# Where the stride of a transposition is paid: on the router's silu stores or on the logits' moving reads

## The chip, the cores and the metric

The kernel runs on one core of a Trainium2 chip. The metric is the device time of one execution in microseconds; before the change it is 195.95 us (median of three runs, 195.76 to 196.84).

## The reference

One block with two halves on x of 4 x 1024 x 128, all in fp32. The first half is a modulated layer norm and a state-space mixer; the second a modulated layer norm and a mixture of experts in which each expert picks its tokens:

```
h = layernorm(x) * (1 + cb) + sb
router_logits = silu(h @ router_w1) @ router_w2           # 1024 tokens x 16 experts, each batch
expert_probs  = softmax(router_logits over the tokens)
expert_weights, token_indices = top_k(expert_probs, 32)   # each expert's best tokens
out = x + gb * combine(expert outputs, weights, indices)
```

The change touches the silu and the product with router_w2.

## The kernel before

Each engine has its own program; semaphores tie them. A batch of 1024 tokens is held as 128 chunks (c) of 8 steps (j), token = 8 c + j; a "unit" is one of the eight halves of a batch (four of its steps, 512 tokens). `norm_rows` and `sum_rows` hold the normalised rows and the running sums in memory.

The second half's opening is a pipeline over the eight units, written out in the loops `for n in range(UNITS + 4)` of TensorE and `for n in range(1, UNITS + 4)` of ScalarE. For unit k: TensorE adds the scan's states into the bank (L973, `states_out`), VectorE gates it (L1306), TensorE projects (L987, `project`), VectorE adds the rows (L1318) and takes moments (L1321 to L1327), GpSimd forms the power (L411, L413), ScalarE normalises (L537, `third_norm`), TensorE transposes (L947, `normalised`), ScalarE modulates (L674), TensorE multiplies by router_w1 (L959, `router`), and ScalarE applies the silu (L682, `router_silu`). The eighth unit is normalised and modulated by VectorE instead (L1335, L1341). The columns of the router's product come in the order (j, c). In the first five units all router products share one PSUM bank, so a product waits for the silu of the one before (`routed_ready`).

The silus' results are `routed`, which lies in the memory of `xs` (the profile calls it xs): 1024 fp32 values in each of 128 partitions for each of four batches, 4 KB a batch. `logits()` multiplies it by router_w2 (16 experts, padded to 32 columns by zeros so that the first and the second half of a batch land in different rows of one result): for both halves and four batches one product with a stationary operand of 32 columns and 512 moving columns. The four batches take the four groups of 32 rows in the result. TensorE then runs eight products whose result nobody reads (`keep_busy`, L761).

VectorE searches the 32 largest logits of each row in four rounds (L1359, L1363, L1364), forms the tokens' numbers (L1366), merges the two halves through TensorE (L1010, L1018) and writes `slot_row` (L1384). GpSimd gathers the picked rows by it (L494); experts (L1109, L1074) and the scatter back (L1090) follow, and VectorE's sums (L1465) go out by DMA. The search reads its row of logits in token order, since its indices are token numbers.

Further names in the rows: L822 and L826 are the first two products of the scan over chunks (`scan_product`); L822's moving operand is `y1v[:, :, :, i]` and L826's `y2v[:, :, :, i]`, every eighth fp32 value of a row. L891 is the scan's input product. L629 is ScalarE's copy of the first half's products out of PSUM, L573 (`seed`) its silu into PSUM.

Of the kernel before, what the change touches and what calls it, by code (L numbers as in the profile page):

```python
# [21 lines left out]
ACT = mybir.ActivationFunctionType  # L22

P = 128
STEPS = 8
# [19 lines left out]
def adaln_block(nc, x, vectors, w_mod, w_in_t, w_in_x, w_out_t, a_pair, c_m, b_m_t, router_w1,  # L45
                router_w2, w1, w2, w3, out):
    B, L, D = x.shape
    CH = L // STEPS
# [7 lines left out]
    HALF = STEPS // 2  # L56
    W = HALF * CH
# [17 lines left out]
    with ExitStack() as ctx:  # L75
# [77 lines left out]
        routed = xs[:, :, :, :].rearrange("p b j d -> p b (j d)")  # L153
# [9 lines left out]
        CH2 = CH // 2  # L163
# [113 lines left out]
        sc_bank, out_bank, tr3_bank, router_bank = bank[2:6], bank[6:8], bank[0], bank[1]  # L277
        router_bank = [router_bank] * (UNITS - 3) + [sc_bank[0], sc_bank[1], sc_bank[2]]
# [253 lines left out]
        def _(act):  # L532
# [85 lines left out]
            for b in range(B):  # L618
# [18 lines left out]
                for k in range(2 * M):  # L637

                    hf, m = k // M, k % M
# [37 lines left out]
            def router_silu(k):  # L677
                b, hf = k // 2, k % 2
                act.wait_ge(router_mm, k + 1)
                act.wait_ge(base_ready, 2 * (b + 1))  # L680
                in_token_order = routed[:, b].rearrange("p (c j) -> p j c", j=STEPS)
                act.activation(in_token_order[:, hf * HALF:(hf + 1) * HALF, :],  # L682
                               router_bank[k][:, :].rearrange("p (j c) -> p j c", c=CH), ACT.Silu
                               ).then_inc(routed_ready, 1)


            for n in range(1, UNITS + 4):
                if n + 1 < UNITS:
                    seed(n + 1)
                if 0 <= n - 2 < UNITS - 1:  # L690
                    third_norm(n - 2)
                if 0 <= n - 3 < UNITS - 1:
                    second_modulation(n - 3)
                if n >= 4:
                    router_silu(n - 4)
# [61 lines left out]
        def _(pe):  # L757
# [94 lines left out]
            for b in range(B):  # L852
# [49 lines left out]
                for k in range(2 * M):  # L902
                    hf, m = k // M, k % M
# [21 lines left out]
            def logits():  # L925

                for h in range(2):
                    for b in range(B):
                        ins = pe.matmul(logit_bank[32 * b:32 * b + 32, :], r2[:, h, :],
                                        routed[:, b, h * (L // 2):(h + 1) * (L // 2)],  # L930
                                        start=(h == 0), stop=(h == 1))
                return ins

# [69 lines left out]
            pe.wait_ge(in_r2, 32)  # L1003
            pe.wait_ge(routed_ready, UNITS)
            logits().then_inc(logits_mm, 1)
            keep_busy(ffn_bank[1], W, W, W, W, W, W, W, W)

# [495 lines left out]
```

## Time and profile before

| | |
|---|---|
| median of three runs | 195.95 us |
| the profiled execution | 196.51 us, its span 194.7 us |
| mean granted TensorE clock | 0.989 of full speed |
| TensorE busy (matmul) | 166.9 us, 86% of the span |
| VectorE busy | 146.0 us, 75% |
| ScalarE busy | 116.6 us, 60% |
| GpSimd busy | 103.6 us, 53% |

A share of busy time is a mean over stages that have different limits; it does not say what an instruction on that engine is worth. That is read from the stage where the instruction stands: which engine waits there, and for whom. Each matmul in fp32 stands as two records in the trace.

### The profile page before, as it was taken

The page shows a single profiled execution, that of the slowest core. Times are in us where ns is not written, and L with a number is a line of the kernel's source. Part 1 is how long each engine was busy: PE and PEld are TensorE (multiplying, and loading weights), DVE is VectorE, ACT ScalarE, POOL GpSimd, SP SyncE. Part 2 cuts the span into 40 slices and gives each one's busy share as a digit, 9 for nine tenths or more (in the row PEclk, how much of TensorE's full clock was granted, in tenths as well). Part 3 has the DMA queues.
Part 4 walks back from the last instruction along what each step waited for, and adds up shares of the span by engine and source line. Part 5 has one row for each costly group of instructions (what it writes and reads, how often), then busy time and mean ns, then how long its engine had stood idle before and what let it go on. Part 6 is the DMA issues. An engine that isn't in the chain of part 4 may idle for free.

```text
span 194.7 us, 4030 instructions
## 1 busy us (share of the span) xinstructions
PE 166.9 (86%) x1388; PEld 117.2 (60%) x1388; DVE 146.0 (75%) x438; ACT 116.6 (60%) x267; POOL 103.6 (53%) x109
## 2 busy tenths in 40 slices
PE   0688899699799899998989996797786898989794
PEld 0364464464564576587867882143444897889793
DVE  2899969999999679969999985698695634142073
ACT  3186989999979954460689989540432553443200
POOL 5387999819604000393999892000678873573400
PEclk9996999999999999999999999999999999999999
DMA  5978820000000000000322352400126378517656
GB/s 119 380 234 256 268 65 0 0 0 0 0 3 2 0 0 0 5 2 0 111 108 108 113 190 80 162 0 0 30 54 198 100 173 234 129 17 214 221 213 221
DMA packets 15076, 19.51 MB, mean 100 GB/s; under 512 B 2512, under 2 KB 9936, under 8 KB 15056
## 3 DMA queue, kind: packets, MB, share of 16 engines
q1 hardware_dynamic: 13968, 17.94, 28.2%
q0 software_dynamic: 1088, 1.31, 3.6%
q8 instruction: 11, 0.18, 0.4%
q14 instruction: 9, 0.07, 0.1%
HBM read 12.69 MB, written 6.55 MB: 99 GB/s over the span
## 4 chain that ended last, share of the span: by engine, by line
PE 32%; DVE 23%; POOL 15%; issue 14%; ACT 9%; DMA 5%; SPq 0%; POOLq 0%; DVEq 0%; ACTq 0%
DVE conv L1193 14%; PE bank L1090 8%; POOL gate_z L494 8%; PE bank L987 4%; POOL rstd L411 4%; ACT xn L537 3%; ACT xhat L537 3%; PE bank L1109 3%; PE bank L876 2%; DVE st L1167 2%; PE bank L973 2%; PE bank L904 2%; DMA xs<-in_x 2%; PE bank L1074 2%; DMA gate_z<-norm_rows,slot_row 2%
## 5 line engine op out<-in xcount | busy, mean ns | idle before, releaser
L1193 DVE SCALAR_TENSOR_TENSOR conv<-u,vec,conv 128x127 f32<-128x127 f32 (+5 forms) x48 | 42.7, 935 | 1.6 <-ACT conv L630 1.1
L411 POOL TENSOR_TENSOR rstd<-var,minus_half 128x8 f32<-128x8 f32 (+1 forms) x16 | 21.8, 1364 | 22.1 <-DVE var L1175 16.7
L494 POOL DMA_INDIRECT gate_z<-norm_rows,slot_row x16 | 16.9, 1057 | 22.1 <-DVE slot_row L1384 17.6
L761 PE MATMUL bank<-win_t,ident 128*128 128x128 f32 (+1 forms) x86 | 26.8, 445 | 0.0
L761 PEld LDWEIGHTS bank<-win_t,ident 128*128 128x128 f32 x86 | 13.4, 198 | 9.2 <-issue 8.8
L1090 PE MATMUL bank<-gate_z,conv 128*128 128x128 bf16 x288 | 16.6, 219 | 1.7 <-issue 1.7
L876 PE MATMUL bank<-xn_t,win_t 128*128 128x512 f32 x32 | 16.2, 613 | 1.6 <-ACT xn_t L562 1.6
L1090 PEld LDWEIGHTS bank<-gate_z,conv 128*128 128x128 bf16 x288 | 16.1, 98 | 2.2 <-issue 2.2
L1109 PE MATMUL bank<-gate_z,experts 128*128 128x128 f32 x128 | 16.2, 278 | 1.3 <-issue 1.3
L987 PE MATMUL bank<-wout_g,y 128*128 128x128 f32 x128 | 16.3, 281 | 0.7 <-DVE y L1306 0.7
L537 ACT ACTIVATE xhat<-hs,neg_shift,rstd 128x128 f32<-128x128 f32 x28 | 11.5, 483 | 8.6 <-POOL neg_shift L413 8.6
L987 PEld LDWEIGHTS bank<-wout_g,y 128*128 128x128 f32 x128 | 15.0, 191 | 2.3 <-DVE y L1306 1.3
L1109 PEld LDWEIGHTS bank<-gate_z,experts 128*128 128x128 f32 x128 | 15.0, 192 | 2.1 <-issue 2.1
L904 PE MATMUL bank<-xn_t,win_t 128*128 128x512 f32 x32 | 16.0, 614 | 0.0
L537 ACT ACTIVATE xn<-hs,neg_shift,rstd 128x128 f32<-128x128 f32 x32 | 12.7, 485 | 0.4 <-POOL neg_shift L413 0.4
L630 ACT ACTIVATE conv<-bank,vec 128x512 f32<-128x512 f32 x16 | 12.5, 779 | 0.0
L537 ACT ACTIVATE xhat<-xs,neg_shift,rstd 128x128 f32<-128x128 f32 x28 | 11.4, 486 | 1.4 <-POOL neg_shift L413 1.4
L642 ACT ACTIVATE gate_z<-bank 128x512 f32<-128x512 f32 x16 | 9.2, 589 | 5.0 <-PE bank L904 5.0
L461 POOL IOTA xn_t<- 128x1024 f32 x1 | 1.0, 1039 | 20.2 <-PE bank L904 20.2
L629 ACT ACTIVATE u<-bank 128x512 f32<-128x512 f32 x16 | 9.5, 593 | 3.7 <-PE bank L876 3.7
L438 POOL TENSOR_TENSOR hs<-xhat,scale_a 128x512 f32<-128x512 f32 x7 | 10.9, 1563 | 0.7 <-ACT xhat L537 0.7
L1306 DVE SCALAR_TENSOR_TENSOR y<-gate_z,bank 128x512 f32<-128x512 f32 x16 | 10.1, 678 | 1.6 <-PE bank L973 1.6
(211 smaller groups left out, 351.0 us busy)
## 6 DMA issues: line engine op xcount, KB each, us to landing
experts<-in_w SPq DMA_DIRECT2D x48, 128.0 KB, 3.1
norm_rows<-xhat SPq DMA_DIRECT2D x8, 256.0 KB, 2.1
sum_rows<-hs SPq DMA_DIRECT2D x8, 256.0 KB, 2.2
hs<-sum_rows SPq DMA_DIRECT2D x8, 256.0 KB, 5.2
out<-hs SPq DMA_DIRECT2D x7, 256.0 KB, 2.5
xs<-in_x SPq DMA_DIRECT2D x3, 512.0 KB, 6.4
xs<-in_x SPq DMA_DIRECT2D x2, 256.0 KB, 4.0
y<-in_w_mod SPq DMA_DIRECT2D x1, 384.0 KB, 4.6
```

What stands on the lines that cost most here:

```text
L411: ins = pool.tensor_tensor(r, var[:, kind, b, j0:j0 + n], minus_half[:, 0:n], ALU.pow)
L438: order.after(pool.tensor_tensor(hs[:, b, tiles], xhat[:, tiles, :], per_row(scale_a, b, HALF), ALU.mult))
L494: pool.indirect_dma_start(out=picked[:, t // B, t % B, :], out_offset=None, in_=norm_rows, in_offset=bass.IndirectOffsetOnAxis(ap=slot_row ...
L537: ins = act.activation(dst(j), src(j), ACT.Identity, scale=rstd[:, kind, b, j0 + j:j0 + j + 1], bias=neg_shift[:, kind, b, j0 + j:j0 + j + 1])
L630: act.activation(conv[:, m, b, hf * W:(hf + 1) * W], src[:, :], ACT.Identity, scale=conv_w[:, CONV_TAPS * (m + 1) - 1:CONV_TAPS * (m + 1)] ...
L761: pe.matmul(dest[:, 0:n], ident[:, :], win_t[:, 0:n], start=True, stop=True)
L876: pe.matmul(take_bank(n)[:, :], win_t[:, m * P:(m + 1) * P], xn_t[:, b % 2, hf * HALF:(hf + 1) * HALF, :], start=True, stop=True).then_inc ...
L904: pe.matmul(take_bank(n)[:, :], win_t[:, INNER + m * P:INNER + (m + 1) * P], xn_t[:, b % 2, hf * HALF:(hf + 1) * HALF, :], start=True, sto ...
L987: ins = pe.matmul(out_bank[k1 % 2][:, k * D:(k + 1) * D], y_pair[:, k1 % 2, k // 2, m, (k % 2) * CH:(k % 2 + 1) * CH], wout_g[:, b, m, :], ...
L1090: ins = pe.matmul(dest[:, k * D:(k + 1) * D], onehot[:, g, b, j * CH:(j + 1) * CH], parts[:, g, i, b, :], start=(g == DG and k == tiles[0] ...
L1109: ins = pe.matmul(ffn_bank[e % FFN_BUFS][:, (half * FH + f) * P:(half * FH + f + 1) * P], experts[:, s, at:at + P], picked_t[:, g % 2, q], ...
L1193: ins = dve.scalar_tensor_tensor(out=out, in0=seen, scalar=tap, in1=out, op0=ALU.mult, op1=ALU.add)
```

## The change

The silu writes its 512 columns where they come, in the order (j, c), contiguously. Token order is made by the reader: the product's moving operand takes the values in the order (c, j), that is eight values 512 bytes apart, then eight more from 4 bytes further on. The order and number of instructions on every engine, the waits and the transfers are the same as before, and the values in the logits too.

```diff
@@ router_silu, ScalarE
                 act.wait_ge(router_mm, k + 1)
                 act.wait_ge(base_ready, 2 * (b + 1))
-                in_token_order = routed[:, b].rearrange("p (c j) -> p j c", j=STEPS)
-                act.activation(in_token_order[:, hf * HALF:(hf + 1) * HALF, :],
-                               router_bank[k][:, :].rearrange("p (j c) -> p j c", c=CH), ACT.Silu
+                act.activation(routed[:, b, hf * W:(hf + 1) * W], router_bank[k][:, :], ACT.Silu
                                ).then_inc(routed_ready, 1)
@@ logits, TensorE
                 for h in range(2):
                     for b in range(B):
+                        in_token_order = routed[:, b].rearrange("p (j c) -> p c j", j=STEPS)
                         ins = pe.matmul(logit_bank[32 * b:32 * b + 32, :], r2[:, h, :],
-                                        routed[:, b, h * (L // 2):(h + 1) * (L // 2)],
+                                        in_token_order[:, h * CH2:(h + 1) * CH2, :],
                                         start=(h == 0), stop=(h == 1))
```

## Rows read from the trace of the kernel before

**Rows 1.** The page's chain that ended last, shares of the span.
```profile
PE 32%; DVE 23%; POOL 15%; issue 14%; ACT 9%; DMA 5%; SPq 0%; POOLq 0%; DVEq 0%; ACTq 0%
```

**Rows 2.** Timeline, all engines from 121 us: start us, length us, engine line op.
```profile
121.43 2.19 PE L959 MATMUL bank<-h_t,r 128*128 128x512 f32 x4
122.50 2.27 ACT L682 ACTIVATE xs<-bank 128x512 f32<-128x512 f32 x2 [0.50 <-PE bank L959]
123.66 1.10 ACT L682 ACTIVATE xs<-bank 128x512 f32<-128x512 f32 x1
124.91 1.92 PE L929 MATMUL bank<-xs,r 128*32 128x512 f32 x16 [1.28 <-ACT xs L682]
126.96 0.70 DVE L1359 MAX8 found<-bank 128x8 f32<-128x512 f32 x1 [1.77 <-PE bank L929]
134.72 0.24 DVE L1366 TENSOR_SCALAR found<-found_at,half_start 128x32 f32<-128x32 uint32 x1
```

**Rows 3.** Waits, 120 to 140 us: who waited for whom, us, times, longest.
```profile
POOL gate_z L494 <- DVE slot_row L1384: 17.6, 1, 17.6
DVE found L1359 <- PE bank L929: 1.8, 1, 1.8
PE bank L929 <- ACT xs L682: 1.3, 1, 1.3
```

**Rows 4.** The chain that ended last, from 123 us: start us, length us, what.
```profile
123.05 14.02 issue
...
137.30 1.18 POOL gate_z L494
...
192.00 0.42 DVE hs L1465
```

**Rows 5.** Busy time by engine from 99.30 to 116.06 us.
```profile
core 0: us, PE busy (x) PEld busy (x) DVE busy (x) ACT busy (x) POOL busy (x), PEclk, DMA share, GB/s
99.30:116.06 16.76, 16.63 (x138) 13.31 (x139) 15.79 (x54) 15.57 (x30) 15.25 (x18) 1.00 0.36 133
```

**Rows 6.** Groups of ScalarE by shape: count | busy us, mean ns | idle before.
```profile
L629 ACT ACTIVATE u<-bank 128x512 f32<-128x512 f32 x16 | 9.5, 593 | 3.7 <-PE bank L876 3.7
L573 ACT ACTIVATE bank<-conv 128x512 f32<-128x512 f32 x16 | 9.0, 601 | 1.4 <-DVE y L1306 1.3
L682 ACT ACTIVATE xs<-bank 128x512 f32<-128x512 f32 x8 | 8.8, 1095 | 0.6 <-PE bank L959 0.5
```

**Rows 7.** Timeline, all engines from 103 us, around the first silu.
```profile
103.19 1.09 ACT L682 ACTIVATE xs<-bank 128x512 f32<-128x512 f32 x1
103.69 0.60 PE L947 MATMUL bank<-ident,xhat 128*128 128x128 f32 x4
104.43 1.10 PE L959 MATMUL bank<-h_t,r 128*128 128x512 f32 x2
```

**Rows 8.** Timeline of TensorE alone, groups of records with strided and contiguous moving operands.
```profile
67.20 1.95 PE L891 MATMUL bank<-xn_t,into_pad 128*128 128x128 f32 x16
69.93 2.14 PE L822 MATMUL bank<-y,last_pad 128*128 128x64 f32 x16
72.77 1.85 PE L826 MATMUL bank<-y,last_pad 128*128 128x8 f32 x16
99.76 1.02 PE L959 MATMUL bank<-h_t,r 128*128 128x512 f32 x2
174.41 1.96 PE L1074 MATMUL bank<-experts,y 128*32 128x128 f32 x64
```

**Rows 9.** Single records of four lines: ns min/median/max, first and last start us.
```profile
L822 PE MATMUL bank<-y,last_pad x16: 297/298/363, 69.9 to 71.8; 128*128 128x64 f32 x16
L826 PE MATMUL bank<-y,last_pad x16: 175/256/256, 72.8 to 74.4; 128*128 128x8 f32 x16
L891 PE MATMUL bank<-xn_t,into_pad x16: 272/275/275, 67.2 to 68.9; 128*128 128x128 f32 x16
L929 PE MATMUL bank<-xs,r x16: 590/592/617, 124.9 to 126.2; 128*32 128x512 f32 x16
```

## The prediction

> **What bounds the kernel now.** I read the shares of the chain of waits first [rows 1]: no engine owns the span, so what an edit is worth has to be read at its own place. The place is the router stage, so the next view is the timeline of all engines from 121 us [rows 2]. The last two of the eight silu instructions (L682) start at 122.50 and run 2.27 us, the second of them from 123.66 for 1.10 [rows 2]. The logits' product (L929) starts at 124.91 and takes 1.92, and VectorE's first maximum over the logits (L1359) starts at 126.96. The waits name the same order: the product waited 1.3 us for the silu, and the maximum 1.8 us for the product [rows 3]. Behind the maximum stands a serial search down to the index write at 134.72. GpSimd's first gather waited 17.6 us for VectorE's slot numbers [rows 3, 4], and from that gather (137.30) to the last addition (192.00) the chain of waits runs on through gathers, expert products and scatter [rows 4]. The printed chain enters the gather from the store of norm_rows with 14.02 us of "issue" [rows 4]. The store was long over by then; the wait that ended last is that of VectorE. So a microsecond more or less between 123.6 and 127 goes one for one into the end: all of that work is behind the logits.
>
> What stands ahead of the last silu is not set by ScalarE. From 99.3 to 116.06 TensorE is busy for 16.63 of 16.76 us at a granted clock of 1.00 [rows 5]; from there the last unit goes through VectorE's sum and moments, GpSimd's power, VectorE's norm and modulation to the eighth router product, the later half of the group that starts at 121.43 and runs 2.19 us, to 123.62 [rows 2]. None of these steps has a silu ahead of it that it needs.
>
> **The change, part by part.** No instruction moves, no wait changes, no DMA changes; eight silus write another address pattern, and eight products read another one.
>
> *The silu's store.* Before, neighbouring elements of an input row land 32 bytes apart, and one instruction takes 1095 ns. With contiguous stores ScalarE takes 593 for a copy out of PSUM of that size (L629) and 601 for a silu into PSUM (L573) [rows 6]. I take 600: 495 ns less for each of eight, 4.0 us of ScalarE time. How much is on the path?
>  - Silu 8 starts at 123.66, just after the eighth router product ended (123.62) and about when silu 7 ended (122.50 + 1.10 = 123.60). A shorter silu 7 (end 123.10) gains nothing, since the product still ends at 123.62. Silu 8 itself ends 0.50 earlier: **-0.50 us**.
>  - Silu 1 starts at 103.19 and ends at 104.28. TensorE's transposes end at 104.29, but router product 2, which needs that silu's bank, starts at 104.43 [rows 7]. That gap goes: **-0.13 us**, inside TensorE's saturated stretch. If VectorE or GpSimd, busy 15.79 and 15.25 of the same 16.76 us [rows 5], are late next, it is 0.
>  - Silus 2 to 6 I cost at 0. TensorE's own products hide them as long as it is saturated, and the path of the last unit over VectorE and GpSimd hides those after 116.06; the two engines ahead of the last silu never ask for them. Without that cover each would be worth up to its 0.5.
>
>  Sum of this half: -0.63 us, between -0.50 and -0.63. It can't be more, as all else is upstream of ScalarE or parallel to it; if the store's stride was not what made the instruction long, it is 0.
>
> *The product's read.* Eight products of 512 columns, each of two records, go in four waves of four, since each takes 32 columns of the array. Contiguous, a wave costs (1.92 - 0.59) / 3 = 0.44 us [rows 2, 9], the pace of any 512-column record: the pair at 99.76 takes 1.02 with 0.59 for the last, so 0.43, or 0.84 ns a column [rows 8, 9]. After the change each next column is 512 bytes away (8 times), then back and 4 bytes on. The trace of before has no such read. Bounds:
>  - Lower: no cost. A record of the contiguous form is already at the rate of all 512-column products, so it can't fall below 0. With that the whole is -0.63.
>  - Nearest row: the scan's first product, L822, reads its moving operand with a step of 32 bytes, 64 columns a record. Its 16 records take 2.14 us, 0.30 for the last: (2.14 - 0.30) / 15 = 0.123 us each [rows 8, 9]. Two rows say what that means. L826 has the same kind of weights (128x128) and only 8 columns: (1.85 - 0.26) / 15 = 0.106, which is the floor that weight loading sets. L891, again 128x128 weights but 128 contiguous columns: (1.95 - 0.275) / 15 = 0.112 [rows 8, 9]. At 0.84 ns a column 64 contiguous columns are 0.054 us and would hide under the 0.106; 64 strided ones don't, and take longer than 128 contiguous ones. Read as a stream, they cost 0.123 / 64 = 1.92 ns a column against 0.84: 1.08 ns more. ScalarE's strided store tells the same size: 495 / 512 = 0.97 ns more an element.
>
>  I take the L822 reading for each of the four streams, with the four still side by side, as they are in L1074 (64 records of 128 columns in 1.96 us, 0.03 us each, where 128 x 0.84 would be 0.107) [rows 8]. A wave then costs 512 x 1.92 = 0.98 in place of 0.43, four waves 4 x 0.55 = **+2.2 us**; by ScalarE's 0.97 it is 4 x 512 x 0.97 = +2.0, and by a plain doubling +1.7.
>
> Sum: +2.2 - 0.63 = **+1.6 us**. The profiled execution took 196.51 us (span 194.7, with 1.8 outside it), so it would be 198.1; the three timed runs have a median of 195.95, so the forecast in their terms is 197.5 us. The likeliest case's own range is 197.0 to 198.0 (a doubling less the whole saving; 2.2 less a part of it).
>
> L822 shows a step of 32 bytes, not 512. The Trainium skill, "SBUF — State Buffer", section "Door 1: The DMA port swizzle", has it that SBUF is read in lines of 16 bytes and that every access to a new line pays; by this rule 32 and 512 bytes are alike, and the sum is the one above. A price that grew with the distance would give more. The trace agrees as far as it goes, with 0.123 us for L822's record and 1095 against 601 ns for the silu.
>
> **The rivals.**
> *A. The strided read is free.* L822's extra 0.016 us a record over L826 could be weight loading and streaming that overlap badly at that shape, at 0.054 us of streaming. Then only the shorter silus count: 195.95 - 0.63 = 195.3 us, not slower. It decides if the read costs under about 0.16 us a wave. Against it stands that 128 contiguous columns (L891) overlap well with the same weights, and that ScalarE's store does pay.
> *B. The four streams get in each other's way.* The four products of a wave read four batches, 4 KB apart, of the same partitions. Contiguous, four streams ran at full pace; that could be because neighbours come with one fetch. If there is one fetch each 0.84 ns for all four, a wave costs 4 x 512 x 0.84 = 1.72, four waves 6.9 in place of 1.7: +5.2 - 0.6 = +4.5, 200.5 us. If each fetch also costs L822's 1.92 ns, a wave costs 3.9, four 15.7, +14.0 - 0.6: 209.3 us. For it speaks only that no row shows four strided streams at once.
> The Trainium skill, "TensorE: Matmul & The Clock Gate", section "Step-by-step: what each phase is for", gives each group of columns a bus and a read interface of its own; by that the streams stay independent and the sum is +1.6, not +4.5. No run here shows it for strided reads.
> *C. The silu stays at 1.1 us* (its length comes from something other than the stride). Then nothing is gained: +2.2, 198.1 us. L629 writes a PSUM bank contiguously in 593 ns [rows 6], which speaks against it.
>
> **How the numbers follow.** The likeliest case 0.48; A, with a small cost included, 0.27; B 0.21, of which 0.17 at about 200.5 and 0.04 far above; C 0.04. The range of 8 in 10 reaches from A to the milder B: 195.2 to 200.7 us. A measurement of this kernel can tell about 0.5%, 1.0 us, from no change. A lies within (-0.3%), and with it a sixth of the likeliest case, where the read merely doubles and all 0.63 is saved: 0.32 for no change, about 0.04 for faster (A, measured a little low), the rest, 0.64, for slower.
>
> **What the changed profile would show.** The silu's row at about 600 ns; the wait of the product for ScalarE down from 1.3 to 0.8 us. The product's group: 3.9 to 4.2 us long with four records at once if the forecast holds, 1.9 if A, 7 or 16 if B. VectorE's first maximum would start 1.6 us later than 126.96, and everything from there to the end the same as before, shifted. Router product 2 would follow its transposes without the gap at 104.3. I would be wrong on the sum if the product's group is not near 4 us, and wrong on the path if the group grows and the end does not move by as much.

## The result

The changed kernel is slower by about 1.4%, a difference smaller than 2% but clear of its interval. Its four runs have a median of 199.35 us (198.22 to 200.41), the kernel before 196.39 us over four runs (195.76 to 196.96); the ratio is 1.0136, with a 95% interval of 1.008 to 1.0193. A second measurement of the same kernel, six runs beside 17 of before on another occasion, gave 1.0162 (1.0111 to 1.0213). The profiled execution took 198.45 us with a span of 196.6, against 196.51 and 194.7. Runs more than 1.5% above the fastest of their kernel are left out of the ratios, and of the comparison of times by clock below.

First the silu and the product. Some lines of the timeline of all engines in the changed kernel, in the order start us, length us, engine line op; L681 is the silu, L928 the logits' product, L1358 the first maximum, L958 the router product:

```profile
121.59 2.19 PE L958 MATMUL bank<-h_t,r 128*128 128x512 f32 x4
122.65 0.60 ACT L681 ACTIVATE xs<-bank 128x512 f32<-128x512 f32 x1 [0.84 <-PE bank L958]
123.82 0.60 ACT L681 ACTIVATE xs<-bank 128x512 f32<-128x512 f32 x1 [0.57 <-PE bank L958]
124.56 4.60 PE L928 MATMUL bank<-xs,r 128*32 128x512 f32 x16 [0.78 <-ACT xs L681]
129.30 0.70 DVE L1358 MAX8 found<-bank 128x8 f32<-128x512 f32 x1 [3.77 <-PE bank L928]
```

Against [rows 2]: the silu is down from 1.10 to 0.60, the product's wait for it from 1.28 to 0.78, and the product is up from 1.92 to 4.60. The router product starts 0.16 us later than before (121.59 for 121.43), the maximum 2.34 later.

Single instructions of the two lines (ns min/median/max):

```profile
L681 ACT ACTIVATE xs<-bank x8: 575/579/597, 103.7 to 123.8; 128x512 f32<-128x512 f32 x8
L928 PE MATMUL bank<-xs,r x16: 1040/1162/1488, 124.6 to 128.0; 128*32 128x512 f32 x16
```

The product's records, all 590 to 617 ns before [rows 9], now spread from 1040 to 1488: the four streams of a wave no longer take equal times. That is where the forecast's picture of the product will turn out too simple.

The waits between 120 and 142 us (who waited for whom, us in total, times, longest), where [rows 3] had 17.6, 1.8 and 1.3:

```profile
POOL gate_z L494 <- DVE slot_row L1383: 19.7, 1, 19.7
DVE found L1358 <- PE bank L928: 3.8, 1, 3.8
PE bank L928 <- ACT xs L681: 0.8, 1, 0.8
```

The chain that ended last begins its last part with the same gather, 2.34 us later than in [rows 4], and ends 1.95 later:

```profile
139.64 1.18 POOL gate_z L494
...
193.95 0.42 DVE hs L1464
```

**A yardstick.** A trace's clock starts with its own first instruction, and the launches differ by up to 1.6 us by the time the router stage begins. So I measure one stretch, the yardstick, in all kernels: from the piece of the chain of waits that is ScalarE's first h_t of the stage to VectorE's first maximum. In the kernel before that is 98.49 to 126.96, 28.47 us. In the changed kernel it is 99.01 to 129.30, 30.29 us. The change costs 1.82 us there. It comes in three pieces: 0.36 gained inside TensorE's saturated stretch, 0.50 gained at the last silu, 2.68 lost in the product.

The first of them in the chain of the changed kernel (start us, length us, what):

```profile
99.01 0.67 ACT h_t L674
...
104.38 0.44 PE bank L946 x4
104.82 0.86 PE bank L958 x2
105.68 1.09 PE bank L972 x16
```

Before, the transposes stood at 103.86 in the same chain, the router product at 104.43 with 1.10, the next product at 105.52. The gap is gone (-0.13), and so is the slower pair of records behind it (0.86 for 1.10). From there to VectorE's sum of the last unit (116.24; 116.08 before) the pieces of the two chains are as long as each other, so the 0.36 is all gained here.

### The profile page after: what moved, and what is told of

Its sections match the earlier page's. It is cut to its first block, busy times and chain, and to the rows that moved or that the text cites. A ratio compares the mean times of both kernels' runs of the same rounds, so it can differ in the third digit from the quotient of the medians.

```text
span 196.6 us, 4030 instructions
## 1 busy us (share of the span) xinstructions
PE 169.0 (86%) x1388; PEld 119.0 (61%) x1388; DVE 146.1 (74%) x438; ACT 113.3 (58%) x267; POOL 102.4 (52%) x109
## 4 chain that ended last, share of the span: by engine, by line
PE 38%; DVE 26%; issue 13%; POOL 7%; ACT 6%; DMA 6%; SPq 1%; POOLq 0%; DVEq 0%; ACTq 0%
DVE conv L1192 14%; PE bank L1089 8%; PE bank L1108 7%; PE bank L986 4%; POOL gate_z L494 4%; DVE st L1166 3%; DMA xs<-in_x 3%; ACT xn L537 3%; PE bank L1073 3%; POOL rstd L411 3%; PE bank L874 2%; PE bank L972 2%; PE bank L902 2%; DMA gate_z<-norm_rows,slot_row 2%; PE bank L958 2%
## 5 line engine op out<-in xcount | busy, mean ns | idle before, releaser
L759 PE MATMUL bank<-win_t,ident 128*128 128x128 f32 (+1 forms) x86 | 25.1, 424 | 0.0
L759 PEld LDWEIGHTS bank<-win_t,ident 128*128 128x128 f32 x86 | 12.9, 191 | 9.8 <-issue 9.5
L1108 PE MATMUL bank<-gate_z,experts 128*128 128x128 f32 x128 | 17.4, 291 | 1.3 <-issue 1.3
L1108 PEld LDWEIGHTS bank<-gate_z,experts 128*128 128x128 f32 x128 | 16.3, 205 | 2.1 <-issue 2.1
L740 ACT ACTIVATE gate_z<-bank 128x256 f32<-128x256 f32 x16 | 6.1, 383 | 10.5 <-PE bank L1108 10.5
L461 POOL IOTA xn_t<- 128x1024 f32 x1 | 1.0, 1040 | 20.2 <-PE bank L902 20.2
```

What stands on the lines that cost most here:

```text
L759: pe.matmul(dest[:, 0:n], ident[:, :], win_t[:, 0:n], start=True, stop=True)
L1108: ins = pe.matmul(ffn_bank[e % FFN_BUFS][:, (half * FH + f) * P:(half * FH + f + 1) * P], experts[:, s, at:at + P], picked_t[:, g % 2, q], ...
```

## Experiment 1: each half alone

Two kernels, each with one half of the change; the edits are shortened, each against the kernel before. Both leave the logits' columns in another order than the reference, so other rows are picked; the amount of work is the same.

```diff
 # silu_only                                            # read_only
-in_token_order = routed[:, b].rearrange(...)           -routed[:, b, h * (L // 2):(h + 1) * (L // 2)],
-act.activation(in_token_order[...], ..., ACT.Silu)     +in_token_order[:, h * CH2:(h + 1) * CH2, :],
+act.activation(routed[:, b, hf * W:(hf + 1) * W],
+               router_bank[k][:, :], ACT.Silu)
```

Silu alone, as expected on record:

> Only the silu's half of the change: contiguous stores, and the logits' product reads contiguously as before. The columns of the logits are then in the order (j, c) and not in token order, so the picked rows have other numbers; the work is the same. Theory 1 (the two halves add up): the silus take 600 ns, router product 2 follows its transposes without a gap and without the slower start behind it, together 0.36 us earlier inside TensorE's saturated stretch, and the last silu ends 0.50 us earlier; VectorE's first maximum comes 0.86 us earlier than in the kernel before, measured from the same point upstream, and the time is 195.1 to 195.6 us against 195.95. Theory 2 (only the last silu is on the path): 0.5 us earlier, 195.4 us. Theory 3 (the change's silu half is lost in the launch's own spread): same as before.

Read alone:

> Only the product's half: silu as before (strided store, 1095 ns), the product reads eight values 512 bytes apart. The columns of the logits are scrambled; the work is the same. Theory 1: the product's group takes 4.6 us as in the changed kernel (before 1.9), so +2.7 us, 198.7 us where before has 195.95. Theory 2 (part of the 4.6 us is from the earlier start, while VectorE or the store still use the memory): the group is shorter than 4.3 us.

Timeline of silu_only:

```profile
125.00 1.92 PE L927 MATMUL bank<-xs,r 128*32 128x512 f32 x16 [0.78 <-ACT xs L681]
127.05 0.70 DVE L1357 MAX8 found<-bank 128x8 f32<-128x512 f32 x1 [1.26 <-PE bank L927]
```

and of read_only:

```profile
124.25 4.64 PE L930 MATMUL bank<-xs,r 128*32 128x512 f32 x16 [1.28 <-ACT xs L682]
129.00 0.70 DVE L1360 MAX8 found<-bank 128x8 f32<-128x512 f32 x1 [4.46 <-PE bank L930]
```

By the yardstick: silu_only 99.45 to 127.05, 27.60 us, which is 0.87 less than before; read_only 97.84 to 129.00, 31.16 us, 2.69 more. 2.69 - 0.87 = 1.82, the whole of the changed kernel's difference. The halves add up, and neither hides the other. In time, silu_only has a ratio of 0.9977 (0.9939 to 1.0015, twelve runs), which can't be told from no change; read_only 1.0143 (1.0063 to 1.0223). In read_only the group takes as long as in the changed kernel although it starts behind the slow silu, so its length doesn't come from the earlier start.

## Experiment 2: which silu pays

As the kernel before, with only the last batch's two silus stored contiguously (the last batch's logits are then in another order):

```diff
+if b == B - 1:
+    act.activation(routed[:, b, hf * W:(hf + 1) * W], router_bank[k][:, :], ACT.Silu
+                   ).then_inc(routed_ready, 1)
+    return
```

> As the kernel before (contiguous read), but with the two silus of the last batch stored contiguously; silus 1 to 6 keep their strided store. The logits of the last batch are then in another order. Theory 1: router product 2 keeps its gap and slow start, so the stretch from ScalarE's first h_t of the router stage to VectorE's first maximum (28.47 us in the kernel before, 27.60 with all eight silus contiguous) is 27.97, 0.50 shorter. Theory 2 (the last silu gives everything, the early gap is caught up later): 27.6.

Measured, in one execution: h_t at 99.26, first maximum at 127.22, 27.96 us, so 0.51 less than before. With all eight it was 0.87. The last two silus together pay 0.51, and the first six 0.36. By the chain above those 0.36 stand behind the first silu, so silus 2 to 6 pay nothing. The first theory held: router product 2 keeps its gap and its slow pair here (1.10).

## Experiment 3: what the strided read costs by itself

Behind the end of the kernel before, groups of products with 512 columns each that nobody reads. Each has a line of its own (shortened):

```diff
+pe.wait_ge(final_ready, UNITS + 1)
+for i in range(4): pe.matmul(wide, ident, flat[:, 0:W])                 # L1154: 4 bytes
+for i in range(4): pe.matmul(wide, ident, flat[:, 0:2 * W:2])           # L1156: 8 bytes
+for i in range(4): pe.matmul(wide, ident, flat[:, 0:4 * W:4])           # L1158: 16 bytes
+for i in range(4): pe.matmul(wide, ident, flat[:, 0:8 * W:8])           # L1160: 32 bytes
+for i in range(4): pe.matmul(wide, ident, <two neighbours, every 32 bytes>)       # L1162
+for i in range(4): pe.matmul(wide, ident, deep[0][:, 0:CH2, :])         # L1164: the change's pattern
+for i in range(4): pe.matmul(<result every 32 bytes>, ident, <contiguous runs>)   # L1166
+for i in range(8): pe.matmul(<rows 32 (i % 4)>, w32, ...)               # L1168 to L1174: four groups of columns
...
```

> The kernel before, and behind its end thirteen groups of products nobody reads, each with 512 columns: one at a time with weights of 128 columns (step of 4, 8, 16, 32 bytes; pairs of neighbours 32 bytes apart; the change's pattern of eight values 512 bytes apart; contiguous read with the result at a step of 32 bytes), then with weights of 32 columns in four groups of columns (contiguous; 32 bytes; the change's pattern in four batches; the change's pattern, all four in one batch), in two groups, and in one group only. Theory 1 (each stream alone pays for a new 16-byte line with each element): one stream at 16 bytes or more costs 1.9 ns a column, 0.97 us a record, where contiguous is 0.43; pairs cost no more than contiguous; and four streams take the same time as one. Theory 2 (the streams of a wave hinder each other): one stream alone costs 0.9 to 1.0 us a record or less, and four together clearly more, with the changed kernel's 1.1 us a wave, and one batch for all four differs from four batches. Theory 3 (distance matters): 512 bytes costs more than 32.

TensorE's timeline. A group's cost is the distance to the start of the next:

```profile
192.44 3.70 PE L1154 MATMUL bank<-xs,ident 128*128 128x512 f32 x8 [0.58 <-DVE hs L1498]
195.98 3.76 PE L1156 MATMUL bank<-xs,ident 128*128 128x512 f32 x8
199.58 7.36 PE L1158 MATMUL bank<-xs,ident 128*128 128x512 f32 x8
206.75 7.53 PE L1160 MATMUL bank<-xs,ident 128*128 128x512 f32 x8
214.10 3.85 PE L1162 MATMUL bank<-xs,ident 128*128 128x512 f32 x8
217.79 7.07 PE L1164 MATMUL bank<-xs,ident 128*128 128x512 f32 x8
224.69 3.61 PE L1166 MATMUL bank<-xs,ident 128*128 128x512 f32 x8
228.23 1.92 PE L1168 MATMUL bank<-xs,r 128*32 128x512 f32 x16
```

A record costs 0.44 us contiguous (3.54 / 8), 0.45 with a step of 8 bytes, 0.90 with 16, 0.92 with 32, 0.46 for pairs of neighbours 32 bytes apart, and 0.86 for the change's pattern. Distance is not what costs: 512 bytes is no dearer than 16. What costs is that no neighbour in the stream shares the 16 bytes. The expectation of 0.97 a record for one strided stream was too high, the one for the pairs held. The Trainium skill, "Advanced Engine Details and Errata", section "SBUF Cachelines", says that it takes at least two hits on a 16-byte line for full speed; the rows for 8 bytes and for the pairs (0.45 and 0.46) against 16 bytes (0.90) agree with it.

L1166 has the other result that matters: a result written at a step of 32 bytes in PSUM costs 0.44 a record, nothing more than a contiguous one. The same page, section "PSUM Cachelines", says that any non-contiguous pattern there slows matmuls significantly. For the result of this product the rows say otherwise (L1166 and L1154 are both 3.54 us from the start of the next group), and they decide here.

## Experiment 4: why four streams take longer than one

One stream of the change's pattern would make the logits' four waves 4 x 0.86 = 3.45 us; with the last record's longer end that is 3.6, and the kernel shows 4.60. A second set of groups, each closed off by a product over the whole array, asks why (shortened):

```diff
+for i in range(8): ... routed[:, i % 4, 0:W]                                    # L1153: contiguous
+for i in range(8): ... deep[i % 4][:, 0:CH2, :]                                 # L1156: as in the change
+for i in range(8): ... deep[0][:, 0:CH2, :]                                     # L1159: all in one batch
+for i in range(8): ... deep[i % 4][:, 4 * (i % 4):4 * (i % 4) + CH2, :]         # L1162: moved 16 bytes each
+for i in range(8): ... deep[i % 4][:, 16 * (i % 4):16 * (i % 4) + CH2, :]       # L1165: moved 64 bytes each
+for i in range(2): ... deep[0][:, 0:CH2, :]                                     # L1168: one stream only
+for i in range(8): ... routed[:, i % 4, 0:1024:4]                               # L1171: 16 bytes, 256 columns
+for i in range(2): ... routed[:, 0, 0:1024:4]                                   # L1174: one such stream
...
+for i in range(4): ... deep[i % 2][:, 0:CH2, :]                                 # L1186: two streams
```

> The kernel before and behind its end twelve groups of products nobody reads, weights of 32 columns, each group closed by a product over the whole array. Question: why four streams of the change's pattern take 1.15 us a record where one takes 0.86. Theory A (four streams 4 KB apart, all at the same place in their batch, collide): the same pattern moved by 16 or by 64 bytes from batch to batch takes 3.6 us for eight products, unmoved 4.6. Theory B (any four streams with a new line for each element collide, wherever they lie): moved ones take 4.6 as well, and four streams with a step of 16 bytes and 256 columns, in four batches, take clearly more than four times the one stream's record (0.45 each, 1.8 in all). Theory C (only streams with different addresses collide): all four in one batch takes 3.6, four batches 4.6. With two and three groups of columns: by A and B more than one stream's time from some number on.

TensorE's timeline:

```profile
193.02 1.92 PE L1153 MATMUL bank<-xs,r 128*32 128x512 f32 x16
195.29 4.60 PE L1156 MATMUL bank<-xs,r 128*32 128x512 f32 x16
200.25 4.47 PE L1159 MATMUL bank<-xs,r 128*32 128x512 f32 x16
205.06 3.67 PE L1162 MATMUL bank<-xs,r 128*32 128x512 f32 x16
209.08 3.64 PE L1165 MATMUL bank<-xs,r 128*32 128x512 f32 x16
213.07 3.62 PE L1168 MATMUL bank<-xs,r 128*32 128x512 f32 x4
217.03 1.99 PE L1171 MATMUL bank<-xs,r 128*32 128x256 f32 x16
219.38 1.97 PE L1174 MATMUL bank<-xs,r 128*32 128x256 f32 x4
230.86 4.05 PE L1186 MATMUL bank<-xs,r 128*32 128x512 f32 x8
```

The probe reproduces the kernel's 4.60 to the hundredth, outside the router stage and with nothing beside it. A single stream's four records take 3.62; two streams 4.05; three 4.47; four 4.60. Moved by 16 bytes from batch to batch, four take 3.67, as one. So the streams do hinder each other, but not from every place: moved by 16 or 64 bytes they don't (3.67 and 3.64), nor with a plain step of 16 bytes (1.99 against 1.97). With a plain step of 32 bytes, four streams of the first probe (L1170) took 0.91 us a wave where one took 0.92 a record. All four in the same batch is hardly better (4.47), so different addresses are not needed for it. By this theory A held, and B and C are out.

Being at the same place is not enough either: the streams must be in step. In the first probe the groups followed each other without a product over the whole array between them, and there two streams of the change's pattern (L1176) ran 0.74 us apart. They show no slow record, and their eight waves took 6.92 us, 0.86 each, as one stream's. In the second probe the same two streams (L1186) started together:

```profile
L1176 PE MATMUL bank<-xs,r x16: 1040/1040/1042, 241.2 to 247.9; 128*32 128x512 f32 x16
L1186 PE MATMUL bank<-xs,r x8: 1055/1130/1243, 230.9 to 233.8; 128*32 128x512 f32 x8
```

Here the waves stand 1.04, 0.98 and 0.92 us apart, so the hindrance shrinks from wave to wave. The excess over one stream is therefore no fixed rate: 0.98 us is what these four waves pay when they start in step. Why the pattern with 512 bytes collides and the plain step doesn't, these rows don't say; that the 512-byte steps bring each stream back to one part of the memory while a plain step moves it on would fit, but is argued only, and no run shows it.

Then two kernels, to see it in place. One moves each batch's read by 16 bytes (it reads some values of the other half, so its logits are others):

```diff
-in_token_order[:, h * CH2:(h + 1) * CH2, :],
+in_token_order[:, h * CH2 + (1 - 2 * h) * 4 * b:(h + 1) * CH2 + (1 - 2 * h) * 4 * b, :],
```

> The changed kernel, but each batch's product reads a pattern moved by 16 bytes against the batch before (it reads some values of the other half, so the logits are others; the work is the same). Theory A of the second probe (streams at the same place of their batch collide): the group takes 3.65 us instead of 4.6 also here, the stretch from h_t to the first maximum 29.3 us in place of 30.3 (before: 28.5), and the time is 0.9 us less than the changed kernel's, 0.9 above before by this stretch. Rival (in the kernel it is something else, VectorE or the DMAs beside it): 4.6 as before.

The other only pairs the halves differently:

```diff
-for h in range(2):
+for turn in range(2):
     for b in range(B):
+        h = (turn + b) % 2
...
-                        start=(h == 0), stop=(h == 1))
+                        start=(turn == 0), stop=(turn == 1))
```

> The changed kernel with the products in another order: a wave takes the first half of batches 0 and 2 and the second half of batches 1 and 3, so only two streams of four stand at the same place of their batch. The result is the same. Theory A: the group takes about 4.05 us, as two streams in the second probe (4.05 against 3.62 for one and 4.6 for four). Theory B (the places of the two halves, 256 bytes apart, collide as well): 4.6.

Timeline of read_moved:

```profile
124.51 4.17 PE L928 MATMUL bank<-xs,r 128*32 128x512 f32 x16 [0.78 <-ACT xs L681]
```

and of mixed_halves:

```profile
124.58 4.61 PE L929 MATMUL bank<-xs,r 128*32 128x512 f32 x16 [0.78 <-ACT xs L681]
```

Moving helps by 0.43 us in the kernel (the yardstick: 98.95 to 128.81, 29.86, so 0.43 less than the changed kernel's 30.29). The probe had promised 0.93, so half of it is missing. The trace says where the missing half is. The first half's eight records keep the probe's pace:

```profile
L928 PE MATMUL bank<-xs,r x8: 1042/1054/1089, 124.5 to 125.4; 128*32 128x512 f32 x8
```

The next wave starts 0.86 us behind them, and all of the loss stands in the second half's records, up to 1359 ns long. Those read from 256 bytes further on and move the other way, which the probe did not try; which of the two it is, no run separates. Mixing the halves gains nothing: 4.61 and 99.03 to 129.34, 30.31 us. The expectation of 4.05 missed; places 256 bytes apart collide as well as equal ones (theory B). In time the two can't be told from the changed kernel: 1.013 (1.0078 to 1.0182) and 1.0157 (1.0111 to 1.0204).

## Experiment 5: a delay of known length at the same place

The timed ratios (1.0136, 1.0162) mean 2.7 and 3.2 us, where the yardstick has 1.82. So a kernel with a delay of known length, made of contiguous products only:

```diff
+for i in range(12):
+    b = i % B
+    pe.matmul(logit_bank[32 * b:32 * b + 32, :], r2[:, 0, :], routed[:, b, 0:L // 2], start=True, stop=True)
 for h in range(2):
     for b in range(B):
```

> The kernel before with twelve more products of the logits' shape, contiguous reads, ahead of the eight (they do the first half again; the result is the same). Question: why the timed runs of the changed kernel stand 3 us above before, where the traces show 1.8 at the first maximum and a half clock at about 154 to 157 us. The twelve are six waves of 0.435: the stretch from h_t to the first maximum grows by 2.6 us. Theory 1 (a delay at this place gives the end its own length, no more): ratio 1.013, no half clock at 154. Theory 2 (any delay of this size moves the gathers and TensorE's wait before 153 us into a half clock): a half clock at about 154 us here too, and more than 2.6 us in the timed runs, ratio 1.018 or more. Theory 3 (the half clock comes from the slow strided reads): none here, while all kernels with the strided read have it.

The yardstick grew as expected, from 99.08 to 130.13: 31.05 us, 2.58 more than before. The timed ratio is 1.016 (1.0118 to 1.0202), 3.1 us. The 2.58 us (1.013) lie inside the interval.

The traces themselves say what becomes of a delay. From VectorE's first maximum to the last addition it is 65.04 us before, 64.65 and 64.80 in the two traces of the changed kernel, 64.82 in filler, and between 64.32 and 65.44 in all eleven traces but the probes'. Behind the logits, then, the changed kernel's traces show no further loss: a delay ahead of the maximum goes one for one into the end, within 0.4 us for the changed kernel and filler and 0.7 for all.

The half clock was another question. Busy times by stretch in the changed kernel (columns as in [rows 5]; the granted clock stands before the DMA's share):

```profile
150.00:154.00 4.00, 2.00 (x13) 1.17 (x12) 1.14 (x3) 0.68 (x2) 3.08 (x4) 1.00 0.73 226
154.00:158.00 4.00, 4.00 (x24) 4.00 (x23) 2.64 (x6) 1.60 (x5) 3.09 (x4) 0.57 0.35 89
```

in the kernel before:

```profile
150.00:154.00 4.00, 3.56 (x31) 3.54 (x32) 2.42 (x6) 1.88 (x6) 3.13 (x3) 1.00 0.42 128
154.00:158.00 4.00, 3.41 (x31) 3.22 (x31) 1.62 (x5) 2.18 (x7) 3.35 (x3) 1.00 0.44 83
```

and, elsewhere in the kernel, in filler:

```profile
141.00:144.00 3.00, 3.00 (x23) 1.73 (x23) 2.06 (x12) 1.56 (x3) 2.39 (x3) 0.50 0.15 44
```

In the changed kernel TensorE works at the lower level, 1.2 GHz, for most of 154 to 158 us, having waited 2.00 us for a gather just before 153.01. That is also in the traces of read_only and of the changed kernel's second profile. The wait alone does not bring it: silu_only waited 1.99 us and the strided result of experiment 6 waited 2.02 at the same gather, and their clock there stayed at 1.00. Nor does the strided read: read_moved and mixed_halves have no low stretch there. Other traces have a stretch at the lower level elsewhere, as filler at 141 to 144 us, the strided result's second profile within 135 to 140, and the kernel before within 16 to 20 us. Theory 1 holds for filler (the time within its interval, no low stretch at 154 us); theories 2 and 3 are out.

What it costs in the profiled execution is small. The expert product that stood at 160.40 before (L1074) stands at 163.70, 3.30 later, and the last addition only 1.95 later. In the kernel before, the chain that ended last still comes from the gathers up to 163.63; in the changed kernel it is TensorE's from 153.01 on. So before had waits at that place that the changed kernel has not, and they leave room for a slower TensorE; this is argued from the two chains.

Over the ten runs of the changed kernel and the twelve of read_only, read_moved and mixed_halves, the mean clock was below 0.98 in 8 of 22; over the runs of before beside them, silu_only, the strided result and filler it was in 7 of 93. What the timed runs have beyond the yardstick goes at least in part with the clock. Taken at the same mean clock of 0.99, the changed kernel's runs average 198.54 us (three runs) and those of before 196.56 (sixteen), 1.98 apart; at 0.974 it is 200.30 (four) against 197.98 (three), 2.3 apart. At 0.98 there is one run of the changed kernel, 197.66, and it lies where before does (197.52, seventeen runs), so averages of so few runs are rough. The first two are near the 1.82 of the traces. The timed medians are further apart, and half of the changed kernel's runs are at 0.974, against 4 of 51 of before. Why the strided versions fall to the lower clock more often is open; no trace of such a run is at hand. Filler, a delay without strided reads, did so in none of its six runs.

## Experiment 6: token order made by the result's address

The first probe says where a transposition is free: in the write of a product's result. This version stores the silu contiguously, reads contiguous runs of 64, and writes each column to its token's place. Its result is the reference's.

```diff
 for h in range(2):
     for b in range(B):
-        ins = pe.matmul(logit_bank[32 * b:32 * b + 32, :], r2[:, h, :],
-                        routed[:, b, h * (L // 2):(h + 1) * (L // 2)],
+        by_step = routed[:, b].rearrange("p (j c) -> p j c", j=STEPS)
+        in_token_order = logit_bank[32 * b:32 * b + 32, :].rearrange("p (c j) -> p j c", j=STEPS)
+        ins = pe.matmul(in_token_order, r2[:, h, :], by_step[:, :, h * CH2:(h + 1) * CH2],
                         start=(h == 0), stop=(h == 1))
```

> Third way to token order: silu stored contiguously, the product reads contiguous runs of 64 values, and its result is written in token order, each next column 32 bytes further in PSUM. The result is the same as before. Theory 1 (what costs is the read side; writes of the array's results into PSUM at a step of 32 bytes cost nothing, as the scan's product L844 in the kernel before, which writes with such a step and takes 0.056 us for 64 columns): the group stays at 1.9 us, and the kernel takes 195.1 to 195.5 us, faster than both. Theory 2 (a non-contiguous result slows the product as much as a non-contiguous operand): group of 4 us or more, time as the changed kernel, 198 us or more.

Its timeline:

```profile
124.01 1.92 PE L929 MATMUL bank<-xs,r 128*32 128x512 f32 x16 [0.78 <-ACT xs L681]
126.06 0.70 DVE L1358 MAX8 found<-bank 128x8 f32<-128x512 f32 x1 [1.26 <-PE bank L929]
```

The group is back at 1.92 us, and the yardstick has 98.46 to 126.06, 27.60 us: 0.87 less than before, all that the shorter silus are worth. Twelve runs give a ratio of 0.9954 (0.9913 to 0.9995). Repeated, beside the changed kernel:

> The version with contiguous store, contiguous read and the result written at a step of 32 bytes, once more, beside the changed kernel on one chip. Theory 1: 0.87 us less than before, ratio 0.9955 to before, and below the changed kernel by 2.7 us. Theory 2 (the first measurement was luck): no difference from before.

> The changed kernel once more, beside the version with the strided result. Theory 1: the router stage takes 1.8 us longer than before, and the ratio is 1.009 to 1.010. Theory 2 (the change costs more than its product, as the median of four runs, +3.0 us, has it): ratio 1.0136 or more.

It gave 0.9964 (0.993 to 0.9999) over twelve runs, against 1.0162 for the changed kernel: a little faster than before both times, with both intervals ending just below 1, and 2% faster than the change. Its second trace has 27.61 us by the yardstick, against 27.60 in the first. In the second profile of the changed kernel the yardstick is 98.06 to 128.35, 30.29 us, the same as in the first to the hundredth.

## Why the prediction was right, and where its steps were not

The sign, the place and the range hold; the likeliest value, 197.5 us, is 1.9 below the measured median, and the likeliest case's own range, 197.0 to 198.0, misses it. As a difference to before, +1.6 was forecast, and the traces have +1.82; that these are so close is in part luck, as the steps show:

*The silu at 600 ns, 0.50 us at the last one.* Held: 579 ns at the median, 0.60 us for the last two, and last_two measured 0.51.

*The gap behind silu 1, 0.13 us.* The mechanism held, the size was too small: 0.36. The step counted the gap, but not that the pair of router records behind it ran slower (1.10 in place of 0.86), as the transposes do that come after a pause (0.63 us at 99.82, 0.44 at 104.38). Nothing else was late in its place, though VectorE is busy 16.29 of 16.76 us there now (99.82 to 116.58).

*Silus 2 to 6 at nothing.* Held, by last_two and by the equal pieces of the two chains behind router product 2.

*The product's read, +2.2 us.* It measured +2.68, and the closeness comes of two errors that partly cancel. The rate of one stream was taken too high: L822's 0.123 us for 64 columns means 1.92 ns a column, but the probe has 0.92 / 512 = 1.80 with that step and 0.86 / 512 = 1.68 for the change's pattern; the short records carried something besides the stream, and what it was no run shows. With 1.68 the term would have been 3.62 - 1.92 = +1.70. The step that failed is "with the four still side by side": four streams of this pattern cost 4.60 where one costs 3.62, another +0.98. That was rival B in kind, but not in price: it was given +5.2, as a fixed rate, and it pays only where streams run in step. The likeliest case had all streams independent. The runs show them independent when contiguous, at plain steps of 16 bytes (1.99 against 1.97) and of 32, and not in this pattern. The Trainium skill, "TensorE: Matmul & The Clock Gate", section "Step-by-step: what each phase is for", gives each group of columns an interface of its own; the measured 4.60 against 3.62 us decides for this pattern. The changed profile was to show a group of 3.9 to 4.2 us; it shows 4.60.

*One for one into the end.* Held: the first maximum and the first gather are both 2.34 us later, and behind the maximum the traces of the changed kernel are within 0.4 us of before. That everything there would be the same, only shifted, did not hold: TensorE falls to the lower clock at 154 us, and the chain that ended last takes another way. The timed runs have 0.9 to 1.4 more than the yardstick's 1.82. The prediction had no term for TensorE's clock; compared at equal clock the difference is 2.0 us at 0.99 and 2.3 at 0.974, so a good part of that excess stands there; how much exactly, so few runs do not settle.

*Rivals.* A (a free read) is out by read_only and the probe. B is right that the streams hinder each other and far off in price. C (a silu that stays long) is out by the silu's row.

## What to carry to other kernels

A transposition that one engine gets rid of can be paid for by another, and it pays to know the price at each address: here a silu store at a step of 32 bytes cost 0.5 us for 512 values; a strided moving read doubled the time of 512 columns (0.44 to 0.86 us), and the product's whole group went from 1.92 to 4.60 with four streams in step; and the strided result cost nothing. Before changing a layout, look for a small product in the trace that already has the pattern on that side, but read its rate with care where its records are short. Then look which of several equal instructions something waits for: of eight shorter silus two paid, the first and the last.

## What the runs showed of the hardware

 - A moving fp32 operand ran at full pace where two neighbours of the stream lay in the same 16 bytes (0.45 us for 512 columns at 8 bytes, 0.46 for pairs) and at half of it where none did (0.90 at 16 bytes, 0.92 at 32, 0.86 for the pattern with 512).
 - Four groups of columns that read with steps of 512 bytes from the same place of their batch, started together, take 4.60 us where one takes 3.62; moved against each other by 16 bytes, 3.67. Two such streams that ran 0.74 us apart lost nothing (no record over 1042 ns), two in step did (up to 1243 ns).
 - A product's result at a step of 32 bytes in PSUM costs what a contiguous one does: 0.44 us for 512 columns.
